# Adding the experts' rows into the output tensor, with computed targets for empty places

## The chip, the cores and the metric

One NeuronCore of a Trainium2 chip runs the whole kernel: an attention layer, the routing of a mixture of experts with its shared expert, and 32 experts. The metric is the device time of one execution in microseconds (us). The engines are TensorE (PE; its weight loads are PEld), VectorE (DVE), ScalarE (ACT), GpSimd (POOL) and SyncE (SP, which only issues transfers here).

## The reference, cut to what matters

Attention (rotary softmax attention and a gated linear attention, averaged) runs on 8 sequences of 512 tokens of width 512, with a residual. The part that follows, on all T = 4096 tokens (`x` is the normalised output of attention; the kernel adds the result to the unnormalised one):

```python
C = int(math.ceil(CF * T / E))                      # 1.25 * 4096 / 32 = 160 places per expert
topk_idx, topk_w = _router(x, router_w, e_bias)     # 4 experts of each token
sort_ix = jnp.argsort(expert_flat)
pos = jnp.arange(T * K, dtype=jnp.int32) - group_start[e_sorted]
valid = pos < C                                     # later tokens of a full expert are dropped
slots_token = jnp.zeros(EC, jnp.int32).at[dest].add(jnp.where(valid, tok_s, 0))
slots_w = jnp.zeros(EC, w_s.dtype).at[dest].add(jnp.where(valid, w_s, 0.0))
Xp = x[slots_token].reshape(E, C, d)
Y = jnp.einsum('eci,eid->ecd', jax.nn.silu(G) * U, W_down)   # G, U: gate and up products of Xp
out = jnp.zeros((T, d), x.dtype).at[slots_token].add(Y.reshape(EC, d) * slots_w[:, None])
shared = jax.nn.silu(x @ shared_gate.T) * (x @ shared_up.T) @ shared_down.T
return (out + shared).reshape(b, s, d)
```

16,384 choices compete for 5,120 places. A place that no token takes adds nothing.

## The kernel before

Three phases run one after the other. **Attention** (until about 2190 us of the span) writes its output to a scratch tensor `x2`. Early on, SP fills a scratch table `rows` (5,120 rows of 528 numbers) with a row for an empty place, and 160 spare rows at the end of a scratch tensor `acc` (L240 to L242).

**Routing** (2190 to about 2574 us) loops over the 8 sequences b, software-pipelined by hand: the order of the calls in each engine's block is the order of execution, and semaphores join the engines. Its constants are loaded by SP (L1152 to L1163), and TensorE, VectorE and POOL wait for all of them (`ALL_LOADS`) before they begin. For each sequence, TensorE turns the normalised tokens (`turn`, L1342), multiplies by the router (`logits`, L1351), counts for each token how many tokens before it chose each expert (`places`, L1361, 14 matmuls with ones and a triangle of ones), and runs the shared expert: `gate_up` for four chunks f of 128 features (L1373), `down` for four tiles of 128 tokens (L1389). Large products are made of three fp16 matmuls, of high and low parts; POOL makes low parts with subtractions, `y_low` (L1189) and `h_low` (L1196). VectorE picks the experts (`group_scores`, `best_groups`, `picks`, `count_picks`), computes weights (`placing`, L1525) and places (`slots`, L1540), and in between the silu products (`silu_product`, L1556) and the residual (L1568). After `slots`, POOL scatters the sequence's rows with 16 indirect transfers into `rows` (`scatter`, L1204), interleaved with the `h_low`s (L1222 to L1229). ScalarE takes sigmoids and high parts; its square root for b + 2 comes between `gate_sigmoid(b, 1)` and `h_high(b, 1)`, and needs VectorE's `statistics(b + 2)`, which follows `slots(b)`. At the end of b, SP stores tokens plus shared expert to `acc` (L1173). At b = 5 it first issues the weights of experts 0 to 4 (L1168 to L1171).

**The experts** (from about 2574 us) run over e = 0 to 31, 160 places in two tiles (`n_ct` = 2) of `ct` = 80 places. SP loads the rows of e (L1698) once POOL has finished `weigh(e - 4)`, and the weights of e + 1 when a buffer of five is free. On POOL, `weigh(e)` (L1713) finds the weight of each place (`mine`, `share`) and its target row (`goal`, L1729); `add(e)` (L1731) waits for the landing of `add(e - 1)` and for the scaled result, and adds two tiles of 80 rows into `acc` with indirect transfers that add in memory (L1738). POOL's order is:

```python
for e in range(2):
    weigh(e)
for e in range(E_):
    if e + 2 < E_:
        weigh(e + 2)
    add(e)
```

ScalarE scales the result (`copy_down`, L1772, L1779) when `weigh(e)` and `add(e - 4)` are through. After the last add has landed, SP and ACT each copy half of `acc` (4 MB each) to the output (`copy_half`, L1685, L1700 to L1709, L1799 to L1801).

Of the kernel before, what the change touches and what calls it, by code (L numbers as in the profile page):

```python
# [6 lines left out]
P = 128  # L7
F32 = mybir.dt.float32
# [8 lines left out]
DM = 512  # L17
# [24 lines left out]
def attention_phase(nc, x, w_q, w_k, w_v, w_o, consts, x2, acc, rows):  # L42
# [3 lines left out]
    with ExitStack() as ctx:  # L46
# [176 lines left out]
        def _(sp):  # L223
# [15 lines left out]
            T, cap = B * SEQ, capacity(B * SEQ)  # L239
# [29 lines left out]
            sp.wait_ge(table_cleared, 32)  # L269
# [714 lines left out]
AT_SLOTS = AT_WEIGHTS + K  # L984
ROW = DM + 16
SETS = 5


class Held:


    def __init__(self, nc, ctx, cap):
# [7 lines left out]
        self.own = sb("own", [ct, n_ct, E_])  # L1000
        self.up_loaded = [ctx.enter_context(nc.semaphore(f"expert_up_loaded{n}")) for n in range(SETS)]
# [24 lines left out]
def routing_phase(nc, x2, router_w, e_bias, shared_gate, shared_up, shared_down, consts, acc_dram, rows_dram, held,  # L1026
# [10 lines left out]
    with ExitStack() as ctx:  # L1037
# [16 lines left out]
        token = sb("token", [P, T // P])  # L1054
        raw = [held.tail_room(n) for n in range(3)]
# [47 lines left out]
        pos_ps = ctx.enter_context(nc.psum_tensor("r_pos_ps", [P, NT, E_], F32))  # L1103
# [33 lines left out]
        slots_step = sem("slots_step")  # L1137
        slots_ready = sem("slots_ready")
# [3 lines left out]
        ALL_LOADS = 16 * 9  # L1142
# [5 lines left out]
        def _(sp):  # L1148
# [12 lines left out]
            sp.dma_start(lower[:], consts["lower"].partition_broadcast(P)).then_inc(loaded, 16)  # L1161
            sp.dma_start(token[:], consts["token"]).then_inc(loaded, 16)
# [162 lines left out]
        def _(pe):  # L1325
# [74 lines left out]
            for b in range(B):  # L1400
                gate_up(b, 0)
# [24 lines left out]
        def _(dve):  # L1426
# [113 lines left out]
            def slots(b):  # L1540
# [6 lines left out]
                nc.vector.tensor_scalar(over[:], pos_ps[:], float(cap), FAR, ALU.is_ge, ALU.mult)  # L1547
                step(tt(slot[:], pos_ps[:], over_tiles(first[:]), ALU.add), 7)
# [5 lines left out]
                nc.vector.tensor_copy(sk_i[:], sk).then_inc(slots_ready, 1)  # L1554

# [71 lines left out]
def expert_phase(nc, T, w, rows_dram, acc_dram, out, held):  # L1627
# [7 lines left out]
    with ExitStack() as ctx:  # L1635
# [14 lines left out]
        share = [sb(f"share{n}", [ct, n_ct]) for n in range(XS)]  # L1650
        goal = [sb(f"goal{n}", [ct, n_ct], I32) for n in range(XS)]
# [22 lines left out]
        copied_out = sem("copied_out")  # L1674
# [9 lines left out]

        def copy_half(eng, n):  # L1685
            part = slice(n * T // 2, (n + 1) * T // 2)
# [287 lines left out]
```

## Time and profile before

| | |
|---|---|
| Time of three runs, us | 2893.93, 2899.8 (median), 2900.33 |
| The profiled execution, us | 2896.66 |
| Its span, us | 2894.5 |
| Mean granted TensorE clock | 0.97 of 2.4 GHz |
| Busy over the span | PE 90%, PEld 59%, DVE 69%, ACT 52%, POOL 48% |
| Stores to `acc` at the ends of sequences 0 and 7 | start 2294.2 and 2573.7 |
| First and last instruction of the adds | start 2600.8 and 2862.7 |

The span is what the profiler records from the first to the last instruction of the execution; the time around it is 2.2 us. Rows of a timeline have the start in us from the start of the span, the duration in us, engine, line, operation and tiles; in brackets stands the idle time of the engine before it, and what released it. "SPq", "ACTq", "POOLq" are issue queues; "issue" is idle time that the profile ascribes to no other engine. A landing is counted from the issue of a transfer.

### The profile page before, as it was taken

How to read it: one execution, taken by the hardware profiler on the slowest of the kernel's cores; microseconds unless marked ns; L12 is line 12 of the kernel's file. 1: busy time of each engine (PE TensorE's matmuls, PEld its weight loads, DVE VectorE, ACT ScalarE, POOL GpSimd, SP SyncE). 2: the span in 40 equal slices, each digit the busy share in tenths (PEclk: the TensorE clock that was granted, in tenths of full speed). 3: DMA queues.
4: the chain of work that ended last, by engine and by line, in shares of the span. 5: the costliest groups of instructions: out<-in, count | busy, mean ns of one | idle time of the engine just before them, and what ended most of it. 6: DMA issues, size and time to landing. Idle time of an engine off the chain costs nothing. (4 is left out here: it accounts for less than half of the span.)

```text
span 2894.5 us, 51945 instructions
## 1 busy us (share of the span) xinstructions
PE 2608.8 (90%) x16740; PEld 1704.9 (59%) x16740; DVE 1995.9 (69%) x4859; ACT 1501.1 (52%) x4527; POOL 1401.9 (48%) x1495
## 2 busy tenths in 40 slices
PE   3899999999999999999999999999984899979882
PEld 2566666666666666666666666666653445447661
DVE  5777667777777776777777767777763677747661
ACT  4555555555555555555555555555542333337661
POOL 3445444544544454455445444544420566745663
PEclk9899999999999999999999999999996999989996
DMA  4500000000000000000000000000002221339985
GB/s 167 184 1 16 1 30 1 16 30 1 1 16 30 1 16 15 16 1 16 30 1 2 16 30 1 1 30 1 1 1 106 88 74 48 142 108 275 269 234 147
DMA packets 65352, 156.75 MB, mean 54 GB/s; under 512 B 13367, under 2 KB 14647, under 8 KB 64256
## 3 DMA queue, kind: packets, MB, share of 16 engines
q1 hardware_dynamic: 48624, 132.91, 13.5%
q0 software_dynamic: 16384, 16.33, 3.1%
q10 hardware_dynamic: 80, 4.19, 0.4%
q8 instruction: 141, 2.31, 0.3%
q14 instruction: 123, 1.01, 0.1%
HBM read 120.31 MB, written 81.40 MB: 70 GB/s over the span
## 5 line engine op out<-in xcount | busy, mean ns | idle before, releaser
L394 ACT ACTIVATE prob<-score_ps,neg_max 128x512 f32<-128x512 f32 (+3 forms) x512 | 271.1, 530 | 363.7 <-DVE neg_max L553 337.1
L278 POOL TENSOR_TENSOR parts<-qk,rope 128x640 f32<-128x640 f32 x128 | 196.9, 1538 | 396.7 <-issue 339.1
L787 PE MATMUL out_ps<-prob_t,val 128*128 128x512 f32 (+3 forms) x1024 | 304.0, 440 | 12.7 <-ACT prob_t L400 10.3
L307 POOL TENSOR_TENSOR decay<-keys 128x512 f32<-128x512 f32 x128 | 134.1, 1047 | 368.1 <-DVE keys L601 368.1
L762 PE MATMUL score_ps<-kr_t,qr_t 128*128 128x512 f16 (+3 forms) x1536 | 284.8, 300 | 13.3 <-ACT prob L394 11.2
L561 DVE TENSOR_SCALAR prob<-prob,inv_sum 128x512 f32<-128x512 f32 (+3 forms) x512 | 249.6, 488 | 18.0
L787 PEld LDWEIGHTS out_ps<-prob_t,val 128*128 128x128 f32 x1024 | 186.2, 192 | 127.2 <-issue 63.1
L432 ACT ACTIVATE soft<-qk,neg_top 128x128 f32<-128x128 f32 x640 | 247.1, 387 | 5.9 <-DVE neg_top L575 2.5
L553 DVE TENSOR_REDUCE neg_max<-score_ps 128x1 f32<-128x512 f32 (+3 forms) x512 | 237.6, 484 | 7.4 <-PE score_ps L764 1.1
L829 PE MATMUL qkv_ps<-wq_high,x_t_high 128*128 128x512 f16 x512 | 196.7, 384 | 15.8 <-DVE wkv_low L501 15.8
L559 DVE RECIPROCAL inv_sum<-row_sum 128x1 f32<-128x1 f32 x512 | 81.5, 159 | 169.9 <-ACT prob L394 169.7
L316 POOL TENSOR_TENSOR k_dec<-decay,keys 128x512 f32<-128x512 f32 x128 | 163.0, 1274 | 68.6 <-ACT decay L448 68.6
L829 PE MATMUL qkv_ps<-wq_low,x_t_high 128*128 128x512 f16 x512 | 196.2, 383 | 0.0
L829 PE MATMUL qkv_ps<-wq_high,x_t_low 128*128 128x512 f16 x512 | 195.8, 382 | 0.0
L400 ACT COPY prob_t<-prob_ps 128x384 f32<-128x384 f32 (+1 forms) x256 | 94.3, 368 | 183.2 <-DVE prob_t L569 183.2
L290 POOL TENSOR_TENSOR rot<-parts 128x320 f32<-128x320 f32 x128 | 110.6, 864 | 157.0 <-DVE parts L581 157.0
L762 PEld LDWEIGHTS score_ps<-kr_t,qr_t 128*128 128x128 f16 x1536 | 135.7, 98 | 83.0 <-ACT prob L394 38.6
L883 PE MATMUL tr_ps<-q_dec,k_dec 128*32 128x128 f32 (+3 forms) x1024 | 177.6, 293 | 5.0 <-DVE q_in L621 2.7
L296 POOL TENSOR_TENSOR soft<-soft,inv_tot 128x512 f32<-128x512 f32 x128 | 144.9, 1132 | 57.9 <-DVE inv_tot L593 57.9
L1738 POOL DMA_INDIRECT acc<-e_yo,e_goal x64 | 114.3, 1786 | 104.9 <-issue 86.5
L883 PEld LDWEIGHTS tr_ps<-q_dec,k_dec 128*32 128x32 f32 (+3 forms) x1024 | 105.5, 149 | 88.5 <-issue 86.5
L1211 POOL DMA_INDIRECT rows<-r_yn,r_sk_i x128 | 129.0, 1008 | 53.9 <-issue 45.5
(266 smaller groups left out, 7600.8 us busy)
## 6 DMA issues: line engine op xcount, KB each, us to landing
held_expert_w<-in_L_ffn_W_gate_dram SPq DMA_DIRECT2D x32, 512.0 KB, 5.0
held_expert_w<-in_L_ffn_W_up_dram SPq DMA_DIRECT2D x32, 512.0 KB, 6.6
held_expert_w<-in_L_ffn_W_down_dram SPq DMA_DIRECT2D x32, 512.0 KB, 7.7
rows<-const_empty_dram SPq DMA_DIRECT2D x1, 10560.0 KB, 38.6
e_xg<-rows SPq DMA_DIRECT2D x32, 330.0 KB, 4.5
x_in<-_attn_hidden_states_dram SPq DMA_DIRECT2D x8, 1024.0 KB, 5.5
x_acc<-_attn_hidden_states_dram SPq DMA_DIRECT2D x8, 1024.0 KB, 5.3
x<-x_acc SPq DMA_DIRECT2D x8, 1024.0 KB, 4.4
```

The source lines that it names most:

```text
L278: nc.gpsimd.tensor_tensor(parts[:, 1, :].rearrange("p (h d) -> p h d", d=HALF), qk[:].rearrange("p (h d) -> p h d", d=HALF), rope[:, i, 1: ...
L296: nc.gpsimd.tensor_tensor(q, q, inv_tot[:, 0:G].unsqueeze(2).to_broadcast([P, G, DH]), ALU.mult).then_inc(soft_query_ready, 1)
L307: nc.gpsimd.tensor_tensor(decay[:, 0:NSUB * P].rearrange("p (c s) -> p c s", s=P), mid.to_broadcast([P, NSUB, P]), run.unsqueeze(1).to_bro ...
L316: nc.gpsimd.tensor_tensor(k_dec[:], decay[:, 0:NSUB * P].rearrange("p (c s) -> p c s", s=P), keys[:, 0:P].unsqueeze(1).to_broadcast([P, NS ...
L394: nc.scalar.activation(prob[:, i % 2, 0:w], score_ps[i % 2][:, 0:w], ACT.Exp, bias=neg_max[:, j:j + 1], accum_out=row_sum[:, j:j + 1]).the ...
L432: ins = nc.scalar.activation(soft[:, h * DH:(h + 1) * DH], qk[:, h * DH:(h + 1) * DH], ACT.Exp, bias=neg_top[:, h:h + 1], accum_out=tot[:, ...
L553: nc.vector.tensor_reduce(neg_max[:, j:j + 1], score_ps[i % 2][:, 0:w], AX_X, ALU.max, negate=True).then_inc(max_ready, 1)
L561: nc.vector.tensor_scalar(prob[:, i % 2, 0:w], prob[:, i % 2, 0:w], inv_sum[:, j:j + 1], None, ALU.mult).then_inc(prob_ready, 1)
L762: nc.tensor.matmul(score_ps[i % 2][:, 0:w], qr_t[p][:, q_, h, i * P:(i + 1) * P], kr_t[p][:, k_, 0:w], start=(n == 0), stop=False)
L787: nc.tensor.matmul(out_ps[:, j * P:SEQ], val[p][:, j, :], prob_t[:, j, j * P:SEQ], start=(j == 0), stop=False, skip_group_check=True)
L829: ins = nc.tensor.matmul(qkv_ps[:, 0:G * DH], x_t[x_part][:, d, i * P:(i + 1) * P], wq[w][:, d, gn * G * DH:(gn + 1) * G * DH], start=(d = ...
L883: ins = nc.tensor.matmul(tr_ps[0][0:m, :].rearrange("p (h t) -> p h t", t=P)[:, :, m - SUB:m], k_dec[:, s, 0:m], q_dec[:, :, m - SUB:m], s ...
```

## The change

`acc` is gone: the routing phase stores to the output tensor, and the experts add into it, so the two copies at the end go. There are no spare rows any more, so a place that no token took needs a target row among the tokens, and a different one for each place of a tile's transfer. It gets the r-th token, in a window of 256 tokens, that did not choose the expert (r is its number in its tile of 80). For each expert e and r, that token's number is the number of tokens in the window with at most r tokens that did not choose e up to and including themselves. In sequence 0 VectorE marks the tokens that did not choose an expert (`free_b`), TensorE counts those before each token (`free_ps`) and VectorE adds (`reached`). In sequences 1 to 4 VectorE makes one comparison each, 128 tokens by 32 experts by 80 numbers (`fillers_within`), into the room of expert sets 3 and 4; at the start of sequence 5 TensorE sums them over the tokens with 128 matmuls (`count_fillers`), and VectorE adds the two halves of a window (`fillers`). SP loads expert weights only after that count. In `weigh`, the target becomes the row's token number plus its empty mark times the filler.

```diff
-            sp.dma_start(acc[T:T + cap, :], consts["empty"][:, 0:DM]).then_inc(table_cleared, 16)
...
+AT_EMPTY = AT_SLOTS + K
 ROW = DM + 16
+NEAR = 2
...
+        self.filler = sb("filler", [ct, n_ct, E_])
...
+        nth = sb("nth", [P, ct])
+        free_b = sb("free_b", [P, n_ct * NEAR, E_], BF16)
+        reached = sb("reached", [P, n_ct * NEAR, E_])
+        within = held.room[:, SETS - 2:SETS, :, :].rearrange("p n m w -> p (n m w)").bitcast(BF16)[:, 0:n_ct * NEAR * E_ * ct].rearrange(
+            "p (i e r) -> p i e r", i=n_ct * NEAR, e=E_)
...
-        ALL_LOADS = 16 * 9
+        ALL_LOADS = 16 * 10
+        COUNTED = n_ct * NEAR + 1
...
             sp.dma_start(lower[:], consts["lower"].partition_broadcast(P)).then_inc(loaded, 16)
+            sp.dma_start(nth[:], consts["places"].partition_broadcast(P)).then_inc(loaded, 16)
             sp.dma_start(token[:], consts["token"]).then_inc(loaded, 16)
...
             for b in range(B):
                 if b == max(B - 3, 0):
+                    assert b >= COUNTED
                     sp.wait_ge(w_ready, 12)
+                    sp.wait_ge(fillers_counted, 1)
                     for e in range(SETS):
                         load_expert(sp, held, w_gate, w_up, w_down, e)
                 sp.wait_ge(summed, NT * (b + 1))
-                sp.dma_start(acc_dram[b * SEQ:(b + 1) * SEQ, :].rearrange("(i p) d -> p i d", p=P), xr[b % RING][:]).then_inc(base_stored, 16)
+                sp.dma_start(out_rows[b * SEQ:(b + 1) * SEQ, :].rearrange("(i p) d -> p i d", p=P), xr[b % RING][:]).then_inc(base_stored, 16)
...
+                if b == 1:
+                    pe.wait_ge(reached_ready, 1)
+                if b == COUNTED:
+                    pe.wait_ge(filler_ready, 1)
...
+                if not b:
+                    for i in range(n_ct * NEAR):
+                        own = i // NEAR * NEAR
+                        for other in range(own, i):
+                            nc.tensor.matmul(free_ps[:, i, :], ones_b[:], free_b[:, other, :], start=(other == own), stop=False)
+                        ins = nc.tensor.matmul(free_ps[:, i, :], before_b[:], free_b[:, i, :], start=(i == own), stop=True)
                 ins.then_inc(places_done, 1)
+
+            def count_fillers():
+
+                pe.wait_ge(within_ready, n_ct * NEAR)
+                for i in range(n_ct * NEAR):
+                    for e in range(E_):
+                        ins = nc.tensor.matmul(filler_ps[:, i // NEAR, e, i % NEAR:i % NEAR + 1], within[:, i, e, :], ones_b[:, 0:1], start=True, stop=True)
+                ins.then_inc(fillers_counted, 1)
...
             for b in range(B):
+                if b == COUNTED:
+                    pe.wait_ge(place_step, PLACE_STEPS * b)
+                    count_fillers()
                 gate_up(b, 0)
...
+                if not b:
+                    nc.vector.tensor_scalar(free_b[:], picked[:, 0:n_ct * NEAR, :], -1.0, 1.0, ALU.mult, ALU.add)
...
+            def fillers_within(i):
+                dve.wait_ge(reached_ready, 1)
+                dve.wait_ge(w_ready, 12)
+                tt(within[:, i, :, :], reached[:, i, :].unsqueeze(2).to_broadcast([P, E_, ct]),
+                   nth[:].unsqueeze(1).to_broadcast([P, E_, ct]), ALU.is_le).then_inc(within_ready, 1)
+
+            def fillers():
+                dve.wait_ge(fillers_counted, 1)
+                nc.vector.tensor_reduce(held.filler[:], filler_ps, AX_X, ALU.add).then_inc(filler_ready, 1)
+                dve.wait_ge(filler_ready, 1)
+                for j in range(1, n_ct):
+                    nc.vector.tensor_scalar(held.filler[:, j, :], held.filler[:, j, :], float(j * NEAR * P), None, ALU.add)
...
                 silu_product(b, 0)
+                if 1 <= b <= n_ct * NEAR:
+                    fillers_within(b - 1)
+                if b == COUNTED:
+                    fillers()
                 if b:
                     slots(b)
...
                     slots(0)
+                    tt(reached[:], free_ps, free_b[:], ALU.add).then_inc(reached_ready, 1)
...
-        def copy_half(eng, n):
-            part = slice(n * T // 2, (n + 1) * T // 2)
-            eng.dma_start(out_rows[part].rearrange("(p r) d -> p (r d)", p=P),
-                          acc_dram[part].rearrange("(p r) d -> p (r d)", p=P)).then_inc(copied_out, 16)
...
             sp.wait_ge(added, ONE_ADD * E_)
-            copy_half(sp, 0)
-            sp.wait_ge(copied_out, 32)
...
                 nc.gpsimd.tensor_tensor(share[n][:].unsqueeze(2), mine[n][:, :, 0:1], mine[n][:, :, 1:2], ALU.add)
-                nc.gpsimd.tensor_copy(goal[n][:].unsqueeze(2), xg[n][:, :, AT_TOKEN:AT_TOKEN + 1]).then_inc(share_ready, 1)
+                for j in range(n_ct):
+                    ins = nc.gpsimd.tensor_scalar(aim[n][:, j:j + 1], xg[n][:, j, AT_EMPTY:AT_EMPTY + 1], held.filler[:, j, e:e + 1],
+                                                  xg[n][:, j, AT_TOKEN:AT_TOKEN + 1], ALU.mult, ALU.add)
+                ins.then_inc(mine_step, 1)
+                pool.wait_ge(mine_step, 4 * e + 4)
+                nc.gpsimd.tensor_copy(goal[n][:], aim[n][:]).then_inc(share_ready, 1)
...
-                    pool.indirect_dma_start(acc_dram, bass.IndirectOffsetOnAxis(ap=goal[n][:, j:j + 1], axis=0), yo[n][:, j, :], None,
-                                            bounds_check=T + cap - 1, oob_is_err=True, compute_op=ALU.add).then_inc(added, 16)
+                    pool.indirect_dma_start(out_rows, bass.IndirectOffsetOnAxis(ap=goal[n][:, j:j + 1], axis=0), yo[n][:, j, :], None,
+                                            bounds_check=T - 1, oob_is_err=True, compute_op=ALU.add).then_inc(added, 16)
...
-            act.wait_ge(added, ONE_ADD * E_)
-            copy_half(act, 1)
-            act.wait_ge(copied_out, 32)
...
+    c["places"] = np.arange(slot_tiles(cap)[1]).astype(np.float32)
...
-    empty[:, AT_TOKEN] = T + np.arange(cap)
+    empty[:, AT_EMPTY] = 1.0
```

## Rows read from the trace of the kernel before

**Rows 1.** Busy time by stretch: us, engines' busy us (instructions), PEclk, DMA share, GB/s.

```profile
2334.00:2374.00 40.00, 37.44 (x207) 19.46 (x206) 29.78 (x79) 14.63 (x25) 25.83 (x25) 1.00 0.20 63
2374.00:2414.00 40.00, 38.58 (x206) 20.22 (x205) 29.62 (x78) 14.73 (x25) 25.79 (x26) 0.96 0.18 58
...
2740.00:2760.00 20.00, 17.17 (x181) 14.25 (x182) 12.95 (x20) 13.00 (x22) 10.75 (x21) 1.00 0.95 260
```

**Rows 2.** DMA issues: out<-in, queue, count, us from issue to landing.

```profile
out_dram<-acc ACTq DMA_DIRECT2D x1, 27.7
```

**Rows 3.** Timeline of ScalarE's queue at the end: start us, us, what.

```profile
2866.45 0.61 ACTq L1687 DMA_DIRECT2D out_dram<-acc  x1
```

**Rows 4.** Timeline of POOL near the end: start us, us, what [idle before].

```profile
2846.11 0.18 POOL L1729 CAST e_goal<-e_xg 80x2 int32<-80x2 f32 x1
2848.06 1.49 POOL L1738 DMA_INDIRECT acc<-e_yo,e_goal  x1 [1.78 <-issue]
```

**Rows 5.** Expert phase: waits, durations (min/median/max, first and last start) and POOL's timeline.

```profile
ACT e_yo L1779 <- POOL e_goal L1729: 78.4, 26, 5.2
...
L1738 POOL DMA_INDIRECT acc<-e_yo,e_goal x64: 1414/1717/2468, 2600.8 to 2862.7; - x64
...
L1720 POOL TENSOR_SCALAR e_mine<-e_xg,held_own x64: 282/792/2140, 2582.5 to 2844.5; 80x4 f32<-80x4 f32 x64
...
POOL acc L1738 <- issue: 86.5, 60, 4.7
...
2641.30 1.50 POOL L1738 DMA_INDIRECT acc<-e_yo,e_goal  x1 [0.97 <-POOL e_goal L1729]
```

**Rows 6.** Timeline of the start of the routing phase.

```profile
2193.53 1.75 SPq L1157 DMA_DIRECT2D r_rw<-in_L_ffn_router_w_dram  x1
...
2197.26 0.64 SPq L1161 DMA_DIRECT2D r_lower<-const_lower_dram  x1
...
2210.04 0.33 DVE L1578 CAST r_before_b<-r_before 128x128 bf16<-128x128 f32 x1 [11.09 <-DMA held_own<-const_own_dram]
```

**Rows 7.** Timeline of VectorE in sequences 0 (first row) and 3.

```profile
2263.76 0.69 DVE L1467 TENSOR_TENSOR r_prod<-r_hot,r_slot 128x512 f32<-128x512 f32 x1
...
2378.96 0.69 DVE L1565 SCALAR_TENSOR_TENSOR r_h<-r_sig,r_up_ps 128x512 f32<-128x512 f32 x1 [1.33 <-PE r_up_ps L1385]
2382.55 0.29 DVE L1547 TENSOR_SCALAR r_over<-r_pos_ps 128x128 f32<-128x128 f32 x1 [2.91 <-PE r_pos_ps L1370]
...
2384.14 1.52 DVE L1467 TENSOR_TENSOR r_prod<-r_hot,r_slot 128x512 f32<-128x512 f32 x1
```

**Rows 8.** Timeline of POOL in sequence 3.

```profile
2380.57 4.55 POOL L1189 TENSOR_TENSOR r_y_low<-r_y_t,r_y_high 128x512 f16<-128x512 f32 x4 [6.49 <-ACT r_y_high L1274]
...
2387.73 1.02 POOL L1211 DMA_INDIRECT rows<-r_yn,r_sk_i  x1 [0.90 <-DVE r_sk_i L1554]
...
2392.58 1.15 POOL L1196 TENSOR_TENSOR r_h_low<-r_h,r_h_high 128x512 f16<-128x512 f32 x1 [1.27 <-ACT r_h_high L1287]
```

**Rows 9.** Timeline of TensorE in sequences 0 and 1: waits for h_low.

```profile
2280.23 0.61 PE L1392 MATMUL r_gate_ps<-r_w_t_high,r_h_high 128*128 128x512 f16 x1 [10.67 <-POOL r_h_low L1196]
...
2322.33 0.39 PE L1392 MATMUL r_gate_ps<-r_w_t_high,r_h_high 128*128 128x512 f16 x1 [1.03 <-POOL r_h_low L1196]
```

**Rows 10.** Places in a window of their own; expert products in the timeline.

```profile
2382.00:2382.36 0.36, 0.35 (x14) 0.35 (x14) 0.00 (x0) 1.00 1.09 427
...
2800.45 0.23 PE L1866 MATMUL e_up_ps<-e_xp_t_high,e_wu_low 128*128 128x160 f16 x1
...
2800.52 0.23 PE L1866 MATMUL e_up_ps<-e_xp_t_low,e_wu_high 128*128 128x160 f16 x1
```

**Rows 11.** Stores ending sequences 1, 2, 3 (duration ns, first and last start).

```profile
L1173 SPq DMA_DIRECT2D acc<-r_xr x1: 366/366/366, 2334.3 to 2334.3; - x1
...
L1173 SPq DMA_DIRECT2D acc<-r_xr x1: 367/367/367, 2374.4 to 2374.4; - x1
...
L1173 SPq DMA_DIRECT2D acc<-r_xr x1: 366/366/366, 2414.8 to 2414.8; - x1
```

More of the change, by code:

```diff
@@ L39, with attention_phase @@
 O_SCALE = 2.0 ** 8
-def attention_phase(nc, x, w_q, w_k, w_v, w_o, consts, x2, acc, rows):
+def attention_phase(nc, x, w_q, w_k, w_v, w_o, consts, x2, rows):
     B = x.shape[0]
@@ L268, in _ @@
             sp.wait_ge(x2_stored, 16 * B)
-            sp.wait_ge(table_cleared, 32)
+            sp.wait_ge(table_cleared, 16)
         @block.gpsimd
@@ L1023, in load_expert, with routing_phase @@
     eng.dma_start(held.down(n), w_down[e].rearrange("(p c) d -> p c d", p=P)).then_inc(held.down_loaded[n], 16)
-def routing_phase(nc, x2, router_w, e_bias, shared_gate, shared_up, shared_down, consts, acc_dram, rows_dram, held,
+def routing_phase(nc, x2, router_w, e_bias, shared_gate, shared_up, shared_down, consts, out_rows, rows_dram, held,
                   w_gate, w_up, w_down):
@@ L1054, in routing_phase @@
         token = sb("token", [P, T // P])
+        n_ct, ct = slot_tiles(cap)
+        nth = sb("nth", [P, ct])
+        assert n_ct * NEAR <= NT and NEAR * P - cap + 1 >= ct
+        free_b = sb("free_b", [P, n_ct * NEAR, E_], BF16)
+        reached = sb("reached", [P, n_ct * NEAR, E_])
+        within = held.room[:, SETS - 2:SETS, :, :].rearrange("p n m w -> p (n m w)").bitcast(BF16)[:, 0:n_ct * NEAR * E_ * ct].rearrange(
+            "p (i e r) -> p i e r", i=n_ct * NEAR, e=E_)
         raw = [held.tail_room(n) for n in range(3)]
@@ L1102, in routing_phase @@
         lg_ps = ctx.enter_context(nc.psum_tensor("r_lg_ps", [P, NT, E_], F32))
-        pos_ps = ctx.enter_context(nc.psum_tensor("r_pos_ps", [P, NT, E_], F32))
+        place_ps = ctx.enter_context(nc.psum_tensor("r_place_ps", [P, 512], F32))
+        pos_ps = place_ps[:, 0:NT * E_].rearrange("p (i e) -> p i e", e=E_)
+        free_ps = place_ps[:, NT * E_:2 * NT * E_].rearrange("p (i e) -> p i e", e=E_)[:, 0:n_ct * NEAR, :]
+        filler_ps = place_ps[0:ct, 2 * NT * E_:(2 * NT + n_ct * NEAR) * E_].rearrange("p (j e i) -> p j e i", e=E_, i=NEAR)
         loaded = sem("loaded")
@@ L1137, in routing_phase @@
         slots_step = sem("slots_step")
+        reached_ready = sem("reached_ready")
+        within_ready = sem("within_ready")
+        fillers_counted = sem("fillers_counted")
+        filler_ready = sem("filler_ready")
         slots_ready = sem("slots_ready")
@@ L1546, in slots @@
                     dve.wait_ge(scattered, ONE_SCATTER * b)
-                nc.vector.tensor_scalar(over[:], pos_ps[:], float(cap), FAR, ALU.is_ge, ALU.mult)
-                step(tt(slot[:], pos_ps[:], over_tiles(first[:]), ALU.add), 7)
+                nc.vector.tensor_scalar(over[:], pos_ps, float(cap), FAR, ALU.is_ge, ALU.mult)
+                step(tt(slot[:], pos_ps, over_tiles(first[:]), ALU.add), 7)
                 step(tt(slot[:], slot[:], over[:], ALU.add), 8)
@@ L1624, in _, with expert_phase @@
                     residual(b, i)
-def expert_phase(nc, T, w, rows_dram, acc_dram, out, held):
+def expert_phase(nc, T, w, rows_dram, out, held):
     cap = capacity(T)
@@ L1650, in expert_phase @@
         share = [sb(f"share{n}", [ct, n_ct]) for n in range(XS)]
+        aim = [sb(f"aim{n}", [ct, n_ct]) for n in range(XS)]
         goal = [sb(f"goal{n}", [ct, n_ct], I32) for n in range(XS)]
@@ L1673, in expert_phase @@
         added = sem("added")
-        copied_out = sem("copied_out")
         turned = sem("turned")
@@ L1722, in weigh @@
                 ins.then_inc(mine_step, 1)
-                pool.wait_ge(mine_step, 3 * e + 1)
+                pool.wait_ge(mine_step, 4 * e + 1)
                 nc.gpsimd.tensor_tensor(mine[n][:], mine[n][:], xg[n][:, :, AT_WEIGHTS:AT_WEIGHTS + K], ALU.mult).then_inc(mine_step, 1)
-                pool.wait_ge(mine_step, 3 * e + 2)
+                pool.wait_ge(mine_step, 4 * e + 2)
                 nc.gpsimd.tensor_tensor(mine[n][:, :, 0:2], mine[n][:, :, 0:2], mine[n][:, :, 2:4], ALU.add).then_inc(mine_step, 1)
-                pool.wait_ge(mine_step, 3 * e + 3)
+                pool.wait_ge(mine_step, 4 * e + 3)
                 nc.gpsimd.tensor_tensor(share[n][:].unsqueeze(2), mine[n][:, :, 0:1], mine[n][:, :, 1:2], ALU.add)
-                nc.gpsimd.tensor_copy(goal[n][:].unsqueeze(2), xg[n][:, :, AT_TOKEN:AT_TOKEN + 1]).then_inc(share_ready, 1)
+                for j in range(n_ct):
[4 more added lines that the diff above has]
+                nc.gpsimd.tensor_copy(goal[n][:], aim[n][:]).then_inc(share_ready, 1)
             def add(e):
@@ L1938, in block_kernel @@
     x2 = scratch("x2", [B, SEQ, DM])
-    acc = scratch("acc", [B * SEQ + cap, DM])
     rows = scratch("rows", [E_ * cap, ROW])
-    attention_phase(nc, x, a["L0_attn_Wq"], a["L0_attn_Wk"], a["L0_attn_Wv"], a["L0_attn_Wo"], consts, x2, acc, rows)
+    attention_phase(nc, x, a["L0_attn_Wq"], a["L0_attn_Wk"], a["L0_attn_Wv"], a["L0_attn_Wo"], consts, x2, rows)
     with ExitStack() as ctx:
@@ L1945, in block_kernel @@
         routing_phase(nc, x2, a["L0_ffn_router_w"], a["L0_ffn_e_bias"], a["L0_ffn_shared_gate"], a["L0_ffn_shared_up"],
-                      a["L0_ffn_shared_down"], consts, acc, rows, held, *w)
-        expert_phase(nc, T, w, rows, acc, out, held)
+                      a["L0_ffn_shared_down"], consts, out.rearrange("b t d -> (b t) d"), rows, held, *w)
+        expert_phase(nc, T, w, rows, out, held)
 _INS = ["L0_attn_hidden_states", "L0_attn_Wq", "L0_attn_Wk", "L0_attn_Wv", "L0_attn_Wo", "L0_ffn_router_w",
```

2 lines of the change are left out of this document (1 added, 1 removed).

## The prediction

> **What bounds the kernel now.** I read the kernel in stretches. The windows by stretch say that in a routing sequence TensorE is busy 37.4 of 40 us, and that in the middle of the expert phase no engine is full, while the 16 DMA engines are at 0.95 [rows 1]. The timeline of the end shows adds, then two copies side by side: the copy issued at 2866.45 us is 27.7 us from issue to landing, which is 2894.15, the end of the span of 2894.5 [rows 2, 3]. Every engine is idle meanwhile, so that copy is exposed in full. In the expert phase the waits say that ScalarE was held 26 times by POOL's routing work (`weigh`, L1729) [rows 5]; POOL holds `weigh` behind the add of an earlier expert, so the chain of adds paces the phase: an add waits for the landing of the one before. Over the phase their first halves start 8.4 us apart (31 steps in 260 us from the 64 instructions' first and last start, [rows 5]).
>
> **The change, part by part.** The sum is made against the profiled execution: 2896.66 us, span 2894.5. The three runs are 2893.93, 2899.8 and 2900.33, so their median is 3.1 above it.
>
> *The copy.* Gone with its 27.7 us: **-27.7**. The kernel then ends with the last add's landing. The clearing of 160 spare rows early in attention goes too; it is one 320 KB store beside some 2,000 us of TensorE work that does not read it: 0.
>
> *One more constant.* All engines start the routing phase on the landing of all constants: VectorE sat 11.09 us until the last of them at 2210.04 [rows 6]. The new load stands ahead of that last one in SP's queue. Issue of such a load took 0.64 us, and 1.75 in the worst case of this stretch [rows 6]; it brings 128x80 numbers where the 0.64 us one brings 128x64, and its landing may add something: **+1.0**, ends 0.6 and 1.75.
>
> *Sequence 0.* VectorE gets one 128x128 `tensor_scalar` ahead of the casts (0.2 to 0.3 us), and its chain ends in the scatters and h_low on POOL for which TensorE waited 10.67 us [rows 9]: **+0.25**, ends 0 and 1. Six small matmuls (0.15 us at 25 ns) and the `reached` add stand beside that wait: 0.
>
> *The comparisons, sequences 1 to 4.* Each is 128x2560 from two SBUF operands. A 128x512 of that kind took 0.69 us uncontended [rows 7]; 0.69 less some 0.16 fixed is 0.53 per 512, so five times that plus 0.16 is 2.8 us. It starts where VectorE ends sequence 3's first product at 2379.65 and then idles 2.91 us until TensorE's places at 2382.55 [rows 7]: it fits by 0.1 us, and VectorE is late by nothing. POOL is not spared. The same form took 1.52 us instead of 0.69 while POOL ran y_low [rows 7, 8], so the two keep each other out. Here VectorE is first, by 0.9 us, and POOL's y_low (4.55 us from 2380.57 [rows 8]) starts about 1.8 us later. POOL has then 0.9 us of waiting for slots and 1.27 us of waiting for ScalarE [rows 8] to swallow this; the first is given up only in part, as descriptor work fills it. I take h_low(1) 0.2 us late. Behind it stand six scatters and the h_low for which TensorE already waits 1.03 us in full-clock sequences [rows 9]: each 0.2 us is paid, **+0.8** over four, ends 0 and 4 (1 us each, should the slots slip too).
>
> The Trainium skill, SBUF — State Buffer, section Who interferes with whom, says that a VectorE operation with two SBUF inputs and a GpSimd one that reads SBUF exclude each other for the whole instruction, by order of issue. By that rule the block is the 1.8 us above, and nothing in the sum changes; if instead the later one merely slowed, the four would cost nothing. The trace agrees with the rule (1.52 against 0.69 us).
>
> *Counting the fillers.* 128 matmuls of 80 weight columns and one moving column go ahead of sequence 5's first gate product, on the engine that bounds the phase. Their inputs are there early (the fourth comparison is done in sequence 4), so only their pace counts. The nearest row has the 14 place matmuls within 0.35 us, 25 ns each [rows 10]; but TensorE had just waited for ScalarE there, and so short a run may have been made ready meanwhile. The longest quick run is the expert products, one each 70 ns, bound by their 160 columns [rows 10]. 128 pairs are 3.2 us by the one and 8.9 by the other. I take the middle, 47 ns, as this run is nine times as long: **+6.0**, ends 3.2 and 8.9. The Trainium skill, TensorE: Matmul & The Clock Gate, section Back-to-back issue gap, has some 62 ns per matmul where the sequencer decodes them in software; as an estimate the run would be 7.9 us and the result 1.9 later than mine.
>
> *The clock after them.* In the windows the granted clock is 1.00 in one sequence and 0.96 in the next, where it fell to its lower level (1.2 GHz) for a few us around the 32 small logits matmuls [rows 1]. Six us of one-column matmuls are a longer stretch of that kind. In the sequences where it falls the span grows from 40.1 only to 40.4 us [rows 11], since the wait of 1.03 us gives way; here it would strike the first products, on which everything of the sequence hangs. A mean of 0.96 over 40 us is 3.2 us at half the speed, in which 1.6 us of work is lost: **+1.6**, ends 0 and 3.2 (two such falls).
>
> *Waits added there.* TensorE's places(5) waits for two small VectorE operations (0.4 us), which have the same 2.91 us gap: 0, and 0.4 without it. SP waits for the count before the 15 loads of experts 0 to 4; behind them stands the store of sequence 5. The loads start some us later and need to be there only 80 us on: 0. If they were needed at once, it would be the 6 us again.
>
> *`weigh` in the expert phase.* Two `tensor_scalar` of 80x1, one more semaphore step. One of the existing ones takes 0.28 us undisturbed and 2.14 at worst [rows 5]; with two pointer operands I put 0.8 us in all, ends 0.6 and 4.3. Near the end an add starts 1.78 us after `weigh`'s last instruction [rows 4]; where `weigh` itself held the add, 0.97 us passed [rows 5]. So 0.8 us of room is there in such a tight case. The mean is higher: of 86.5 us idle in 60 cases the 30 second halves have 0.3 each, which leaves 2.6 for a first half, 1.6 us of room [rows 5]. ScalarE's copies and SP's x loads move by 0.8 us, but a result is needed two adds later: **0**. Ends -7 and +7: the loads that share the DMA engines with the adds are issued 0.8 us later in each period of 8.4 us, which may lift or hinder a landing by 0.3 us, times 24 experts.
>
> *The target.* Adds and stores go to the output tensor. No row times an add there: 0, and 0.3 us each way as above.
>
> Sum: -27.7 + 1.0 + 0.25 + 0.8 + 6.0 + 1.6 = -18.05, so 2878.6 for an execution like the profiled one. The runs shown lie 2.7 below to 3.7 above it; I lean by 1.4 towards their median: **2880**.
>
> **The rivals.**
> 1. *The adds slow down* (0.3 us per expert, for the tensor or for the phase of the loads). For: DMA engines at 0.95. Against: no row speaks for a slower tensor, and `weigh` moves no bytes. 2880 + 31 x 0.3 = 2889.
> 2. *The adds get quicker*, as loads come later: 2880 - 7 to -9 = 2872. Same evidence, other sign.
> 3. *Slower: `weigh` becomes the pace.* POOL's small operations are held up by VectorE's splitting of weights; one took 2.14 us instead of 0.28 [rows 5]. Price: if `weigh` grows by 2.0 us (0.8 plus a block of 1.2), 1.2 us over the tight case's room of 0.8, 31 times: +37, 2917. It decides where the idle time ahead of the adds falls to 0.97 us in most experts, and the sign turns when `weigh` grows by some 1.7 us. Against: the mean room of 1.6 us swallows most of it.
> 4. *The tail stays*: the change does not do what it says, because the end of the program has to wait as long for the output in another way. 2880 + 27.7 = 2908. Against: the adds' landing is as visible as the copies'.
> 5. *Everything in routing at its upper end* (8.9, 3.2, 1.75, 1, 4 in place of 9.65): +9.2, 2889.
>
> **How the numbers follow.** Forecast 0.70, rival 1 0.09, rival 2 0.10, rival 5 0.06, rival 3 0.03, rival 4 0.02. Low end 2869 takes in rival 2 and the lower ends of the count and clock; high end 2890 takes in rivals 1 and 5. A measurement of this kernel can tell about 0.3% (8.7 us) from no change: the bound of "faster" is 2891. Rivals 3 and 4 are past 2908.5 or just short of it, and some of 1 and 5 lands beyond 2891: faster 0.91, same 0.05, slower 0.04.
>
> **What would show it.** The copies and their 27.7 us are gone, and the span ends within 1 us of the last add's landing. The routing phase's wait for constants is 1.0 us longer than the 11.09. Comparisons take 2.8 us each, y_low starts at their end, TensorE's wait for h_low in sequences 1 and 2 is 1.2 and not 1.03 us. The count is one run of 128 starts of 25 to 70 ns, with a fallen clock right behind it. In the expert phase the adds keep their 8.4 us of period and the idle time ahead of them shrinks by the growth of `weigh`. I am wrong if the adds' period moves by more than 0.3 us, if the count takes over 10 us, or if a comparison runs into the slots.

## The result and the profile after

| | before | after |
|---|---|---|
| Median of 22 runs each, us | 2899.29 | 2890.82 |
| Lowest and highest | 2893.43, 2902.94 | 2887.2, 2897.43 |
| Ratio to before, 95% interval | | 0.9977 [0.9971, 0.9982] |
| The profiled execution, its span | 2896.66, 2894.5 | 2890.16, 2888.3 |

By the ratio's interval the change gains 5.2 to 8.4 us where 19 were forecast (the two medians differ by 8.5, the two profiled executions by 6.5), and the median lies 0.8 us above the range. Cut by stage, in us of the span:

| Stage | before | after | change | forecast |
|---|---|---|---|---|
| to routing's first load | 2190.1 | 2188.8 | -1.3 | 0 |
| routing, to the start of its last store | 383.6 | 393.3 | +9.7 | +9.65 |
| last store to first add | 27.2 | 27.1 | -0.1 | 0 |
| first half of expert 0's add to that of expert 31 | 260.1 | 267.9 | +7.8 | 0 |
| from there to the end of the span | 33.6 | 11.3 | -22.3 | -27.7 |

Nothing of the change runs before routing; its -1.3 is how two executions differ. Two rows are off: the tail by 5.4 us and the adds by 7.8. (A "first half" is the first of the two transfers of an expert's add.)

**The tail.** The timeline of POOL at the end of the kernel after (start us, us, what, [idle before]) answers to [rows 3, 4]:

```profile
2862.13 0.64 POOL L1784 TENSOR_SCALAR e_aim<-e_xg,held_filler 80x1 f32<-80x1 f32 x2
2862.84 0.18 POOL L1788 CAST e_goal<-e_aim 80x2 int32<-80x2 f32 x1
2864.05 1.49 POOL L1797 DMA_INDIRECT out_dram<-e_yo,e_goal  x1 [1.03 <-issue]
...
2877.05 1.40 POOL L1797 DMA_INDIRECT out_dram<-e_yo,e_goal  x1 [3.38 <-issue]
2878.76 1.40 POOL L1797 DMA_INDIRECT out_dram<-e_yo,e_goal  x1 [0.30 <-issue]
```

The copies are gone. But the last issue ends at 2880.16, and the span only at 2888.3. A drain is the instruction that is recorded at the end of an engine's block of the program. Drains are no rows of these views, as they are not counted as busy; the raw records of the traces have them (kernel, start us, ns, engine, operation):

```
before  2866.61  5274  GpSimd  DRAIN
before  2894.28     7  Sync    DRAIN
after   2882.67    41  GpSimd  COMPARE_BRANCH
after   2882.83  5277  GpSimd  DRAIN
after   2888.15    17  GpSimd  EVENT_SEMAPHORE
```

At the end of its block POOL drains for 5.3 us. Before, that began when the last add had landed and ran beside the copies, which took 27.7 us from the same moment; now it is the tail. -27.7 + 5.3 gives -22.4, and -22.3 was measured.

**The adds.** Durations and first and last start of the adds' 64 instructions, then of the new operations in `weigh`, in the kernel after (against [rows 5]):

```profile
L1797 POOL DMA_INDIRECT out_dram<-e_yo,e_goal x64: 1402/1497/2450, 2609.2 to 2878.8; - x64
...
L1784 POOL TENSOR_SCALAR e_aim<-e_xg,held_filler x64: 325/326/333, 2592.7 to 2862.4; 80x1 f32<-80x1 f32 x64
```

The issues are no longer than before, the new operations take the 0.33 us each that were expected of them, and where an add was held tightly ([1.03 <-issue], above) the room before it shrank as forecast. Yet the 64 starts spread over 269.6 us where they took 261.9: each period, from one expert's first half to the next one's, grew by 0.25 us. By the raw records, SP is released 3.41 us after the start of `weigh` (mean of experts 4 to 27), where it was 2.34 before. So SP's queue, which loads the rows and weights of the experts to come, waits longer for POOL (total us, times, longest; before and then after):

```profile
SPq L1697 <- POOL e_goal L1729: 147.5, 24, 9.0
```

```profile
SPq L1753 <- POOL e_goal L1788: 161.1, 24, 9.5
```

**Routing** did as it was told. The wait for constants, against [rows 6], and the new load, in timelines of the kernel after:

```profile
2196.19 1.30 SPq L1179 DMA_DIRECT2D r_nth<-const_places_dram  x1
...
2209.26 0.33 DVE L1634 CAST r_before_b<-r_before 128x128 bf16<-128x128 f32 x1 [11.61 <-DMA held_own<-const_own_dram]
```

The second comparison, in sequence 3, where [rows 7, 8] had the gap; VectorE, POOL, then TensorE a sequence earlier:

```profile
2378.92 2.82 DVE L1508 TENSOR_TENSOR held_expert_w<-r_reached,r_nth 128x2560 bf16<-128x2560 f32 x1
2381.91 0.29 DVE L1590 TENSOR_SCALAR r_over<-r_place_ps 128x128 f32<-128x128 f32 x1 [0.17 <-PE r_place_ps L1394]
...
2379.93 6.67 POOL L1209 TENSOR_TENSOR r_y_low<-r_y_t,r_y_high 128x512 f16<-128x512 f32 x4 [6.48 <-ACT r_y_high L1294]
...
2361.81 0.39 PE L1430 MATMUL r_gate_ps<-r_w_t_high,r_h_high 128*128 128x512 f16 x1 [0.81 <-POOL r_h_low L1216]
```

2.82 us as worked out, with 0.17 us left of the gap. POOL's four y_low subtractions grew from 4.55 to 6.67 us, but TensorE's wait for h_low is 0.81 and not longer than 1.03. By the raw records the first of the four is recorded from 2379.93 and takes 2.83 us instead of 1.15; VectorE's comparison ends 1.81 us after that start. The count, in TensorE's timeline, and the windows over it and behind it (stretch, length, then busy us of PE, PEld, DVE, ACT, POOL; granted clock, DMA share, GB/s):

```profile
2453.11 5.69 PE L1408 MATMUL r_place_ps<-r_ones_b,held_expert_w 128*80 128x1 bf16 x128
2458.66 0.59 PE L1423 MATMUL r_gate_ps<-r_y_high,r_w_t_high 128*128 128x512 f16 x1
```

```profile
2452.90:2458.60 5.70, 5.70 (x130) 5.60 (x128) 2.85 (x8) 0.00 (x0) 0.38 (x1) 0.89 0.52 189
2458.60:2464.00 5.40, 5.40 (x17) 1.98 (x16) 0.00 (x0) 0.02 (x1) 0.00 (x0) 0.50 0.74 255
```

128 matmuls in 5.6 us are 44 ns each as a mean of two paces. By the raw records the clock fell at 2457.30, 1.3 us before the end of the count; up to there the starts were 38 ns apart (median), behind it 67. It stayed at its lower level until 2464.12. The stores at the ends of sequences 4 and 5 show what that costs:

```profile
L1193 SPq DMA_DIRECT2D out_dram<-r_xr x1: 384/384/384, 2454.0 to 2454.0; - x1
...
L1193 SPq DMA_DIRECT2D out_dram<-r_xr x1: 401/401/401, 2502.4 to 2502.4; - x1
```

48.4 us where the trace of before has 40.1: 5.6 for the count and 2.7 for the clock, which is half of the 5.5 us at the lower level behind the count.

### The profile page after: what moved, and what is told of

Its sections match the earlier page's. It is cut to its first block and busy times, and to the rows that moved or that the text cites. A ratio compares the mean times of both kernels' runs of the same rounds, so it can differ in the third digit from the quotient of the medians.

```text
span 2888.3 us, 52288 instructions
## 1 busy us (share of the span) xinstructions
PE 2620.3 (91%) x16874; PEld 1713.8 (59%) x16874; DVE 2008.0 (70%) x4867; ACT 1501.9 (52%) x4527; POOL 1437.4 (50%) x1559
## 3 DMA queue, kind: packets, MB, share of 16 engines
q8 instruction: 142, 2.33, 0.3%
## 5 line engine op out<-in xcount | busy, mean ns | idle before, releaser
L1797 POOL DMA_INDIRECT out_dram<-e_yo,e_goal x64 | 111.1, 1736 | 82.7 <-issue 70.3
```

## The experiments

Ratios are to the kernel before, run on the same chip in five rounds. Runs 1 to 4, 5 to 8 and 9 to 12 each shared one chip. "Adds" is the time from the first to the last of the 64 starts, "tail" from the start of the last expert's first half to the end of the span.

### 1. No wait for the last add

The kernel after, without POOL's wait for the last landing, so that its drain may begin earlier:

```diff
-            pool.wait_ge(added, ONE_ADD * E_)
```

> The changed kernel without POOL's own wait for the landing of the last add at its end; SP still waits for it, so the program ends no earlier than that landing. In the changed kernel 5.7 us pass between that landing (about 2882.6) and the end of the span (2888.3), and before the change only 0.4 us passed after the copies' landing. Theory A: POOL ends the block with 5.3 us of work of its own (a drain) that starts when its last wait is over; it was hidden behind the copies and is now exposed. It then starts some 2.4 us earlier (at 2880.2, the end of the last add's issue) and the kernel is 2.4 us faster than the changed one, about 2888.4. Theory B: the drain waits for the outstanding adds and then takes its 5.3 us: no gain, 2890.8. Theory C: the 5.7 us belong to the whole program and not to POOL: no gain either.

2888.5 us, ratio 0.9965 [0.9953, 0.9977]. The tail is 8.63 us instead of 11.28, close to what theory A had. The last issue, in POOL's timeline, ends at 2884.98:

```profile
2883.58 1.40 POOL L1797 DMA_INDIRECT out_dram<-e_yo,e_goal  x1 [0.30 <-issue]
```

POOL's drain is recorded from 2882.20, before that issue, for 8.08 us, so it ends at 2890.28, 5.3 us behind it. In the kernel after, POOL first waits 2.67 us for the landing (2880.16 to 2882.83) and then drains as long. So the 5.3 us follow POOL's last work, not the landing, and the wait ahead of the drain adds to it: the 2.65 us of the tail are its price. The medians alone do not show it: the ratio's interval overlaps that of the kernel after.

### 2 and 3. Only the target; the old `weigh`

Run 2 keeps the target and takes out everything that finds fillers. An empty place gets a row past the last token, and the transfer leaves such rows out:

```diff
-                                            bounds_check=T - 1, oob_is_err=True, compute_op=ALU.add).then_inc(added, 16)
+                                            bounds_check=T - 1, oob_is_err=False, compute_op=ALU.add).then_inc(added, 16)
...
-    empty[:, AT_EMPTY] = 1.0
+    empty[:, AT_TOKEN] = T + np.arange(cap)
```

> Only the target is changed against the kernel before: shared-expert sums and experts' adds go to the output tensor, the copies are gone. Nothing of the fillers is computed, weigh is as before; empty places aim past the last token and their rows are skipped by the bounds check instead of being added somewhere with weight 0. Against before: -27.7 for the copies and +5.3 for POOL's drain, 22.4 faster. If adds to the output tensor land later (theory T, 0.25 us per expert), only 14.6 faster; if the adds keep their period (theory W: the longer weigh is what stretched it), the full 22.4, about 2877. Rows that are skipped may also shorten the adds' period, which would show in the period of the adds.

2865.84 us, ratio 0.9885 [0.9871, 0.9900]. Run 3 has the same empty rows and the `weigh` of before, but computes the fillers (unused) in routing:

> The changed kernel with its whole filler computation in the routing phase, but weigh takes the target from the row as before (two tensor_scalar and one semaphore step fewer per expert); empty places are skipped by the bounds check. Theory W (the longer weigh stretched the adds' period by 0.25 us, 7.75 us in all): 7 to 8 us faster than the changed kernel, 2883. Theory T (the output tensor is the slower target) and theory N (chance between executions): as the changed kernel, 2891. Its difference to the kernel with the target alone is the price of the filler computation in routing, 9.65 us by the stores at the ends of the sequences.

2869.33 us, ratio 0.9902 [0.9888, 0.9917]. Both are quicker than any theory had it, by some 11 and 14 us. The adds take 252.3 and 251.1 us, ten less than before. The DMA queues over 2600 to 2870 us say why; before, then run 2 (packets, MB, share of 16 engines):

```profile
q0 software_dynamic: 6144, 10.49, 26.1%
```

```profile
q0 software_dynamic: 6144, 5.63, 14.6%
```

4.86 MB are missing. By the raw records 2,384 of the 5,120 row packets carry 8 bytes in run 2 instead of 2,048: so many places are empty. The kernels before and after read, add and write those rows of zeros. This mixed two things in run 3, which so doesn't price `weigh`; runs 4 to 6 were made for that. What the pair does give is the routing part: 383.7 and 391.5 us in the profiles. The medians are 3.5 us apart, and their intervals overlap.

### 4 to 6. What in `weigh` lengthens the adds

All three start from the kernel before, with its copies and its target. Run 4 has the longer `weigh`, which reads a column that is zero here:

```diff
-                nc.gpsimd.tensor_copy(goal[n][:].unsqueeze(2), xg[n][:, :, AT_TOKEN:AT_TOKEN + 1]).then_inc(share_ready, 1)
+                for j in range(n_ct):
+                    ins = nc.gpsimd.tensor_scalar(aim[n][:, j:j + 1], xg[n][:, j, AT_EMPTY:AT_EMPTY + 1], held.own[:, j, e:e + 1],
+                                                  xg[n][:, j, AT_TOKEN:AT_TOKEN + 1], ALU.mult, ALU.add)
+                ins.then_inc(mine_step, 1)
+                pool.wait_ge(mine_step, 4 * e + 4)
+                nc.gpsimd.tensor_copy(goal[n][:], aim[n][:]).then_inc(share_ready, 1)
```

> The kernel before with the longer weigh alone: two more tensor_scalar of 80x1 with two pointer operands and one more semaphore step per expert; they add zero times a constant to the token number, so nothing else changes. Theory W: the adds' period grows by 0.25 us and the kernel is 7 to 8 us slower than before, 2907. Theory T and N: no change beyond 1 us, since the add waits for the landing of the one before and not for weigh.

2904.95 us, ratio 1.0021 [1.0013, 1.0030]; adds 269.0 us against 261.9. The whole of the loss is here without the new target. Run 5 puts the same two operations and the same step behind the release, so that POOL is as busy but SP and ScalarE go on as before; run 6 differs from it in one line, so that only SP's load of x waits for them too:

```diff
-                    sp.wait_ge(share_ready, e - XS + 1)
+                    sp.wait_ge(x_free, e - XS + 1)
```

> The kernel before, with two tensor_scalar and one semaphore step more per expert on POOL, as in the long weigh, but placed behind weigh's last step: ScalarE and SP are released as early as before, and only POOL is busy 0.7 us longer. Nothing uses their result. The long weigh cost 6.6 us (0.21%, interval 0.13 to 0.30%). Theory P (POOL's own time stretches the period): 6 to 7 us slower than before. Theory L (what is released later by weigh, SP's loads or ScalarE's copies, stretches it): as before, within 1.5 us.

> As the previous one, but SP waits for the end of the added instructions before it loads the next rows (and, behind them in its queue, the next expert's weights); ScalarE is released as early as before. Theory L for the loads: the 6 to 7 us come back with this one and not with the previous one, since the loads then move by 0.7 us against the adds on the same DMA engines. If neither shows them, ScalarE's later release is the cause; if both do, POOL's own time.

Run 5: 2901.17 us, 1.0002 [0.9993, 1.0011], adds 264.1. Run 6: 2907.59 us, 1.0026 [1.0017, 1.0035], adds 270.8. The adds of the three:

```profile
L1745 POOL DMA_INDIRECT acc<-e_yo,e_goal x64: 1402/1498/2483, 2600.4 to 2869.4; - x64
```

```profile
L1745 POOL DMA_INDIRECT acc<-e_yo,e_goal x64: 1403/1582/2455, 2607.0 to 2871.1; - x64
```

```profile
L1745 POOL DMA_INDIRECT acc<-e_yo,e_goal x64: 1402/1600/2489, 2602.1 to 2872.9; - x64
```

POOL's longer work costs nothing that the medians show; the later release of SP's queue costs it all. SP waited for POOL for 150.3 us in run 5 and for 161.5 in run 6 (before: 147.5), and was released 2.41 and 2.91 us after the start of `weigh` on average. Four executions with the `weigh` of the kernel after range from 269.6 to 273.3 us in the row of the adds (after, runs 9, 1 and 7), so 2 us of run 5 mean nothing, while 7 and 9 do.

### 7. The count in four parts

32 matmuls at a time ahead of `down` in sequences 1 to 4:

```diff
+                if 1 <= b < COUNTED:
+                    pe.wait_ge(place_step, PLACE_STEPS * (b + 1))
+                    count_fillers(b - 1)
```

> The changed kernel with the count of the fillers taken in four parts of 32 matmuls, in sequences 1 to 4, each just before the down products, where TensorE waits 1.03 us for h_low in full-clock sequences; nothing is left ahead of sequence 5. In the changed kernel sequence 5 took 48.4 us instead of 40.1: 5.6 us of matmuls, and 2.7 us of gate products at half clock behind them. Expected: sequence 5 back at 40.1, sequences 1 to 4 up by 0.3 to 1.4 us each (1.4 us of matmuls against the wait), 3 us in all, so 5 us faster than the changed kernel, 2886. If the clock falls in each of them, it costs up to 1.6 us more per sequence and the gain is nearly gone.

2890.86 us, ratio 0.9968 [0.9958, 0.9979]. The 2886 expected was not reached. In the profile, sequences 1 to 7 take 279.4 us, as in the kernel before (279.5), against 288.5 in that of the kernel after and 283.8 to 283.9 in runs 1, 3 and 10, which have the block too: the count vanishes in waits when it comes in fours. The median doesn't settle how much of that arrives: the interval overlaps that of the kernel after. This profile lost elsewhere what it gained here, with a first sequence of 108.6 us against 104.7, and adds of 273.3 against 269.6. Runs 1 and 9 have a first sequence as long (108.6 and 108.2), and against them the whole routing phase is 4.5 and 5.7 us shorter (388.0 us against 392.5 and 393.7).

### 8. Skipped rows and no last wait

Run 2 without POOL's last wait:

> The kernel with the target alone (rows of empty places skipped by the bounds check) and without POOL's last wait. The two gains should add: 2865.8 less 2.6, 2863. If POOL's drain is shorter or longer with fewer rows in flight, it shows here.

2867.59 us, ratio 0.9883 [0.9866, 0.9900]. The expected 2.6 us did not come: the median shows nothing, as run 2 has 0.9885. In run 2 POOL had waited only 1.3 us for the last landing (2857.27 to 2858.56), so the tail fell from 9.93 to 8.65 us; the adds took 255.4 us in this profile against 252.3.

### 9 and 10. The kernel after again, and with an early release

Run 9 is the kernel after unaltered, as the neighbour of 10 to 12:

> The changed kernel once more, unaltered, on the same chip as the three below, so that they can be compared with it and not only with the kernel before. Expected: 0.9977 of before, as in its own timing (0.9971 to 0.9982).

2891.72 us, ratio 0.9977 [0.9966, 0.9987], as in the result. Run 10 has the same operations in another order: all that read the row buffer come first, and SP is released after the last of these, 2.33 us after the start of `weigh` on average, where it is 3.36 in run 9 (2.34 before). POOL has one semaphore step fewer, and ScalarE is released only at the end, 3.12 us after that start. Cut to its core:

```diff
-                    sp.wait_ge(share_ready, e - XS + 1)
+                    sp.wait_ge(x_free, e - XS + 1)
...
+                pool.wait_ge(mine_step, 3 * e + 1)
+                nc.gpsimd.tensor_tensor(mine[n][:], mine[n][:], xg[n][:, :, AT_WEIGHTS:AT_WEIGHTS + K], ALU.mult).then_inc(x_free, 1)
```

> The changed kernel with weigh's steps in another order: everything that reads the loaded rows (the two comparisons, the two target computations, the product with the weights) comes first, and SP may load into the buffer after that; the two sums and the conversion of the target follow. POOL does as much as in the changed kernel, but SP is released 1.5 us after weigh's start instead of 2.4 (1.75 before the change). Theory L (a later release of the loads stretched the adds' period): the 6 to 8 us come back, 2884, a ratio of 0.995. Theory P: no change, 2891.

2881.42 us, ratio 0.9944 [0.9931, 0.9958]; adds 261.4 us, those of the kernel before (261.9). Runs 9 and 10, SP's waits for POOL and the adds:

```profile
SPq L1753 <- POOL e_goal L1788: 160.8, 24, 9.1
...
L1797 POOL DMA_INDIRECT out_dram<-e_yo,e_goal x64: 1402/1500/2536, 2609.1 to 2880.6; - x64
```

```profile
SPq L1755 <- POOL e_mine L1784: 146.3, 24, 9.1
...
L1798 POOL DMA_INDIRECT out_dram<-e_yo,e_goal x64: 1402/1492/2459, 2608.6 to 2870.0; - x64
```

One order of the same instructions against another is worth 10 us. ScalarE's release is out as a cause with it: run 6 had it as early as before and lost the time, run 10 has it late and lost nothing.

Where the time sits is in the raw records, which have the landings. The 31 periods, in us, split at the end of the second half's issue and at the landing (the last landing recorded ahead of the next add):

| Kernel | both issues | to the landing | to the next issue | sum |
|---|---|---|---|---|
| before | 120.9 | 113.6 | 25.6 | 260.1 |
| after | 117.7 | 120.2 | 30.0 | 267.9 |
| run 4 | 118.2 | 121.4 | 27.7 | 267.3 |
| run 5 | 116.6 | 115.2 | 30.6 | 262.4 |
| run 6 | 121.6 | 116.6 | 30.9 | 269.1 |
| run 9 | 119.6 | 121.6 | 28.5 | 269.8 |
| run 10 | 117.5 | 113.6 | 28.7 | 259.7 |

In at least 26 of the 31 periods of every kernel here the next issue starts within 1.0 us of the landing, so it is the landing that an add waits for, and not its result. With the late release landings take 7 to 8 us more in the kernel after and in runs 4 and 9, and run 10 takes that back. Run 6 has 3 of its 9 us there, and the rest in the other two columns.

### 11 and 12. Together

Run 11: skipped rows, no last wait, and the early release (no fillers at all, so the target row is cast first and SP goes on after the product). Run 12: fillers as in the change, with the spread count, no last wait and the early release.

> The kernel that skips the rows of empty places and has no last wait on POOL, with the early release (about 1.1 us after weigh's start instead of 1.75). If an earlier release shortens the period beyond the old one as a later release lengthened it, 0.6 us earlier give 5 us: 2862, a ratio of 0.987. If the old phase was already good enough, no change to 2867.

> The changed kernel with all that should help while the fillers stay: the count in four parts, no last wait on POOL, the early release. The count in parts alone showed a routing phase shorter by 5 us in its profile and no gain in its median; if that was chance of the executions, this one is 2.5 + 7 + 5 us faster than the changed kernel, 2876 (0.992); if spreading the count gains nothing, 2881 (0.994).

Run 11: 2856.18 us, ratio 0.9859 [0.9844, 0.9874], 41 us below the kernel before and the quickest of all, with 6 us more of gain than expected. Run 12: 2872.37 us, ratio 0.9913 [0.9899, 0.9927], 4 us below the better of its two forecasts and 9 below run 10: in the profiles 3.4 of these are in routing, 2.8 in the adds and 2.7 in the tail. The adds of run 11 took 247.8 us, those of run 12 258.6:

```profile
L1772 POOL DMA_INDIRECT out_dram<-e_yo,e_goal x64: 1416/1502/2467, 2598.6 to 2846.4; - x64
```

## Why the prediction was wrong, and where it was right

**The copies: right, but the sentence behind them failed.** "The kernel then ends with the last add's landing" holds of nothing that drains. The 27.7 us were exposed in full and are gone; POOL's drain of 5.3 us had run beside them, and no view that I read shows a drain. It is a small case of rival 4, whose full form (27.7 us in another way) is false. Of the gap between the 2878.6 of the sum and the 2890.16 of the profiled execution, 5.4 us are this step.

**`weigh`: the term of 0 failed.** I had named the place and the size: "Ends -7 and +7: the loads that share the DMA engines with the adds are issued 0.8 us later". It came out beyond the upper end, +7.7 us on 261.9 in the kernel after and up to +11.4 in runs 9, 1 and 7, whose `weigh` is the same. That is rival 1, by its second cause; the first, a slower tensor, is out, since run 4 has the loss with the old target. Rival 3 is out as well: POOL's added time alone costs nothing (run 5). My reason against rival 1, that `weigh` moves no bytes, looked at the wrong thing, since `weigh` decides when bytes move. Shown is that the release of SP's loads does it (runs 6 and 10, from both sides; run 4 has it without the new target), and that in the kernel after and in runs 4 and 9 the time is in the landings. Why a later load lengthens a landing is only argued: the adds share DMA engines at 0.95 [rows 1] with 512 KB weight loads that SP issues behind the x load. In the last four periods, behind the last load, a landing came 2.4 to 2.6 us after the second issue in every kernel, and 3.4 to 4.3 on average in the 27 before. No run changed the loads themselves.

**Routing: near in sum, with its terms shifted.** The two profiled executions give +9.7 against +9.65, and that they agree so closely is chance: the five kernels with the whole block have 392.5 us on average, the seven without fillers 384.5, which is +8.1, and the terms are off either way. The count was 44 ns per matmul against 47, as a mean over 38 at the full clock and 67 at the lower; the estimate of 7.9 us from the Trainium skill's page TensorE: Matmul & The Clock Gate, section Back-to-back issue gap, is too high here, and the measured 5.6 us decide. The clock behind it cost 2.7 us against 1.6 in this execution, less in others: with the block, sequences 1 to 7 took 283.8 to 283.9 us in three kernels and 285.5 in run 9, so +4.4 to +9.1 over the 279.5 of before, against my 0.8 + 6.0 + 1.6. The comparisons cost nothing, for 0.8: the rule of the SBUF page (SBUF — State Buffer, section Who interferes with whom, of the Trainium skill) held for the block, as y_low's first subtraction took 1.7 us more, and VectorE's instruction had 1.8 us to go when it started; but the slack on POOL swallowed all of it, where I had let a fifth of a microsecond through. Sequence 0 was dearer than I had it: over the profiles of seven kernels with fillers the first store comes 107.7 us after the phase's first load (104.7 to 108.6), over seven without 105.0 (103.9 to 106.9), against my +1.25. Some 1.6 of these 2.7 us are the wait for constants (21.65 us from the first load to VectorE's start against 20.1); in the two executions of the result it was only 0.5.

**The other terms of 0** held: clearing, the wait before SP's weight loads (the stage from the last store to the first add is 27.1 us for 27.2), and the target tensor.

By the forecast's own terms, 2878.6 + 5.4 (drain) + 7.8 (adds) - 1.3 (attention) - 0.1 - 0.3 (time around the span, 1.86 instead of 2.16) is 2890.1, the profiled execution of the kernel after. My range ended at 2890 because it held no term for a drain, and so not the adds' upper end and the drain together.

## What to carry to other kernels

When a tail goes, list what else ran beside it, the records that count as idle among them: POOL's drain at the end of this kernel costs its 5.3 us as soon as nothing covers it. An operation that lies off the path may still hold a release: read the buffer first, release it, and then do the rest. And before work is spent on dummy rows, count them: here almost half of the places were empty. Leaving them out of the transfer, in place of finding targets for them, gained 25 us more than the change did (run 2 against the kernel after), of which 9.6 are in routing and 17 in the adds by the profiles.

## What the runs showed of the hardware

- POOL's drain at the end of its last block took 5.27 to 5.28 us in every kernel that waited for the last add first, and ended 5.3 us behind the last issue in the four that did not (runs 1, 8, 11 and 12). At the end of the routing block it took 1.28 us in every kernel; no run here tells why the two differ. In the kernel before, SP's and ACT's last drains took 7 and 14 ns.
- Rows that an adding indirect transfer leaves out save their bytes and their time: 4.86 of 10.49 MB, and some 10 us of the adds' 261.9 (runs 2 and 3). The packets are as many as before (6144).
- A shift of 0.6 to 1.1 us in the release of the loads of each period, with no byte and no transfer more, moved the adds by 7 to 10 us in both directions (the kernel after, runs 4, 6 and 10).
- A run of 128 matmuls with 80 weight columns and one moving column started 38 ns apart at the full clock and 67 ns apart behind the fall of the clock in its last 1.3 us; the granted clock was 0.50 over the 5.4 us behind it. In four parts of 32 (runs 7 and 12) all four kept 38 ns.
